# Graph network on one core: edge rows sorted by source in three passes, each pass summed beside the next one's scatter

## What was changed

The 1664 tiles are cut into passes of 768, 512 and 384. Each pass has its own order by source and its own stretch of `rows_by_src` (55, 39 and 31 chunks of 16 tiles, 125 in all). When a pass has landed, its chunks are read back and summed, two after each chunk of picks, while the next pass is picked and scattered; only the 31 chunks of the last pass are summed after the scatters, by the old loop. In the overlapped sums VectorE alone builds the key one-hots, TensorE zeroes the banks by a product with zeros, and VectorE adds to `Y`. The pad tiles are now two for each block and pass (2 x 294), with one register load for each in place of two, and 46 fixed ones, written in four transfers. The ranks by source are counted for a group of four tiles together (99 columns, accumulated over four products, in place of 396), and the place within the group is added afterwards in `positions`. The step tables are transposed by TensorE and go through memory in two plain transfers, in place of five scattered ones; the digits for the counts are taken from the packed edges three turns later.

The diff, cut to its core:

```diff
+PASSES = (768, 512, 384)
+NPASS = len(PASSES)
+PADS = EPAD - E
+USED = [n + BLOCKS for n in PASSES[:-1]] + [(PASSES[-1] * P - PADS) // P + BLOCKS]
+SCHUNKS = [-(-(n + BLOCKS) // CH) for n in PASSES]
+FIRST_C = [sum(SCHUNKS[:z]) for z in range(NPASS)]
+TILES_BY = [sum(PASSES[:z + 1]) for z in range(NPASS)]
+OV = FIRST_C[-1]
+FCH = SCHUNKS[-1]
+FBODIES = FCH // RSLOTS
+ALLC = OV + FCH
+SUMS = ALLC * CH
+SS = -(-SUMS // P)
+ROWS_D = SUMS * P
+
+
+def pick_phases():
+
+    plan, at = [(0, 1, None, 0)], 1
+    for z in range(NPASS - 1):
+        a = -(-(-(-(TILES_BY[z] + BLOCKS) // CH)) // 2)
+        plan.append((at, a, None, 0))
+        s, n = FIRST_C[z], SCHUNKS[z]
+        plan.append((a, a + 1, s, 4))
+        full = n // 4
+        plan.append((a + 1, a + full, s + 4, 4))
+        at = a + full
+        if n % 4:
+            plan.append((at, at + 1, s + full * 4, n % 4))
+            at += 1
+    plan.append((at, PAIRS, None, 0))
+    return [p for p in plan if p[1] > p[0]]
+
+
+PICK_PHASES = pick_phases()
+D_OWN = NPASS * DW
+D_BLK = D_OWN + NPASS * NLO
+D_COL = D_BLK + NPASS * DROWS
+T_BLOCK, T_SLOT, T_NEED, T_PICK, T_END = 0, SB, 32, 32 + SB, 64
+TABR = T_END + G
...
+        def own_blocks(slot):
+            return blk1h[:, slot, :].rearrange("p (q b) -> p q b", q=G)
+
+        def rank_before(slot):
+
+            for q in range(G):
+                m = nc.tensor.matmul(rank_ps, before_b[:, :], own_blocks(slot)[:, q, :], start=False, stop=True,
+                                     skip_group_check=True)
+            return m
+
...
+        def rows_used(r):
+
+            return 16 * len(range(r, OV, 2)) if r < 2 else 0
+
+        def rows_turn(s, k):
+
+            return (s - k) * 8 + 16 
+
+        def pick_loop(engine, body):
+
+            for a, b, s0, n in PICK_PHASES:
+                def pair(j):
+                    for k in range(2):
+                        sums = [((j - a) * 4 + s0 + i, (s0 + i) % 2) for i in range(2 * k, min(2 * k + 2, n))] if n else []
+                        body(j, k, sums, s0 if j is a and k == 0 and s0 in FIRST_C else None)
+                if b - a == 1:
+                    pair(a)
+                else:
+                    with engine.Fori(a, b) as j:
+                        pair(j)
 
 
...
+            def tables_out():
+                sp.wait_ge(S("tables_kept"), 1)
+                sp.dma_start(tables_d, tables_i[:, :]).then_inc(S("row_out_d"), 16)
+                sp.dma_start(needs_d, needs_i[32:32 + SB, :]).then_inc(S("row_out_d"), 16)
+
...
+            sp.wait_ge(S("lastrow_set"), 1)
+            fixed = 0
+            for z in range(NPASS):
+                for c in range(USED[z] // CH, SCHUNKS[z]):
+                    q = max(0, USED[z] - c * CH)
+                    sp.dma_start(rows_d.rearrange("(c p k) w -> c p k w", p=P, k=CH)[FIRST_C[z] + c][:, q:CH, :],
+                                 const("pad").unsqueeze(1).to_broadcast([P, CH - q, RW])).then_inc(S("pads_out"), 16)
+                    fixed += 16
+            wait(sp, "pads_out", fixed)
+
+            def pad_tile(a, b):
+
+                t = sp.value_load(lastrow[0:1, a, ds(b, 1)], min_val=0, max_val=ROWS_D - CH * P + CH - 1)
+                sp.dma_start(rows_d[ds(t, P, CH), :], const("pad")).then_inc(S("pads_out"), 16)
+
+            def pad_tiles(b):
+
+                sp.wait_ge(S("pads_out"), b * 32 + fixed)
                 plain(sp)
-                for a in range(two):
-                    c = sp.value_load(lastrow[0:1, a, 0, ds(b, 1)], min_val=0, max_val=CHUNKS - 1)
-                    q = sp.value_load(lastrow[0:1, a, 1, ds(b, 1)], min_val=0, max_val=CH - 1)
-                    sp.dma_start(flat_v[ds(c, 1), :, ds(q * RW, RW)].rearrange("a p w -> (a p) w"), const("pad")) \
-                        .then_inc(S("pads_out"), 16)
+                for a in range(2):
+                    pad_tile(a, b)
 
...
+            with sp.Fori(1, padded // RGROUPS) as j:
...
+            def landed(z):
+                for r in range(RGROUPS):
+                    sp.wait_ge(S(f"ring_dma{r}"), GATHERED + TILES_BY[z] // (RGROUPS * G) * G * 16)
+
+            def srows_in(s, k):
+                sp.dma_start(srows[k].rearrange("p a w -> p (a w)"), rows_v[ds(s, 1), :, :].rearrange("a p w -> (a p) w")) \
+                    .then_inc(S(f"rows_in{k}"), 16)
 
...
+            def feed(j, k, sums, first):
+                c = j * 2 + k
+                if first is not None:
+                    z = FIRST_C.index(first)
+                    landed(z)
+                    for s, h in ((first, first % 2), (first + 1, 1 - first % 2)):
+                        wait(sp, "sum_done", (s - 1) * GPC)
+                        srows_in(s, h)
+                if not (isinstance(c, int) and c + 2 >= CHUNKS):
+                    sp.wait_ge(S("pick_oh"), (c + 1) * GPC)
+                    loc_in(c + 2, k)
+                for s, h in sums:
+                    after = [FIRST_C[z + 1] for z in range(NPASS - 1) if isinstance(s, int) and s < FIRST_C[z + 1]]
+                    if not (isinstance(s, int) and s + 2 >= after[0]):
+                        sp.wait_ge(S("sum_done"), (s + 1) * GPC)
+                        srows_in(s + 2, h)
+
+            pick_loop(sp, feed)
 
 
             sp.wait_ge(S("picked"), GROUPS)
...
-            with sp.Fori(1, BODIES) as j:
+            with sp.Fori(1, FBODIES) as j:
                 for r in range(RSLOTS):
-                    sp.wait_ge(S("sum_done"), ((j - 1) * RSLOTS + r + 3) * GPC)
+                    sp.wait_ge(S("sum_done"), ((j - 1) * RSLOTS + r + 3) * GPC + OV * GPC)
                     rows_in(j * RSLOTS + r, r)
-            for r in range(CHUNKS - BODIES * RSLOTS):
-                sp.wait_ge(S("sum_done"), ((BODIES - 1) * RSLOTS + r + 3) * GPC)
-                rows_in(BODIES * RSLOTS + r, r)
+            for r in range(FCH - FBODIES * RSLOTS):
+                sp.wait_ge(S("sum_done"), ((FBODIES - 1) * RSLOTS + r + 3) * GPC + OV * GPC)
+                rows_in(FBODIES * RSLOTS + r, r)
 
 
...
-                        vs.tensor_tensor(ranked[:, g % 2, :, :], rank_ps, blk1h[:, g, :, :], ALU.mult).then_inc(S("rank_read"), 1)
+                        own_ranks = ranked[:, g % 2, :].rearrange("p (q b) -> p q b", q=G)
+                        vs.tensor_tensor(own_ranks, rank_ps.unsqueeze(1).to_broadcast([P, G, NBK]), own_blocks(g), ALU.mult) \
+                            .then_inc(S("rank_read"), 1)
                         block_onehots(n + 1, (g + 1) % G)
                         dve.wait_ge(S("rank_read"), n + 1)
-                        vs.tensor_reduce(posE[:, ds(n * G, G)], ranked[:, g % 2, :, :].rearrange("p b q -> p q b"),
-                                         axis=AX.X, op=ALU.add)
+                        vs.tensor_reduce(posE[:, ds(n * G, G)], own_ranks, axis=AX.X, op=ALU.add)
...
+            def sum_keys(s, k, g):
+
+                if g == 0:
+                    dve.wait_ge(S(f"rows_in{k}"), rows_turn(s, k))
+                wait(dve, "sum_done", (s - 1) * GPC + g + 1)
+                vs.tensor_tensor(skeys[g].rearrange("p (q e) -> p q e", e=P),
+                                 srows[k][:, g * G:(g + 1) * G, KEY:KEY + 1].to_broadcast([P, G, P]),
+                                 iota_f.unsqueeze(1).to_broadcast([P, G, P]), ALU.is_equal).then_inc(S("key_oh_v"), 1)
+
+            def sum_add(s, g, offs):
+
+                n = s * GPC + g
+                dve.wait_ge(S("sum_done"), n + 1)
+                wait(dve, "bank_free", n)
+                yb = Y[:, ds(offs[g], 512)]
+                vs.tensor_tensor(yb, yb, bank(GPC + g), ALU.add).then_inc(S("bank_free"), 1)
+
+            def picks_and_sums(j, k, sums, first):
+                offs = [group_offsets(s, sumrow, (regs, regs_o)[i]) for i, (s, h) in enumerate(sums)]
+                layer1_pick(j, k)
+                for i, (s, h) in enumerate(sums):
+                    for g in range(GPC):
+                        sum_keys(s, h, g)
+                        if i:
+                            sum_add(sums[0][0], g, offs[0])
+                for g in range(GPC if sums else 0):
+                    sum_add(sums[-1][0], g, offs[-1])
+
+            dve.wait_ge(S("steprow_in"), 96)
+            pick_loop(dve, picks_and_sums)
 
 
...
+            def overlapped_sum(s, h):
+
+                step_offsets(s, sumrow)
+                for g in range(GPC):
+                    pe.wait_ge(S("key_oh_v"), s * GPC + g + 1)
+                    wait(pe, "bank_free", (s - 1) * GPC + g + 1)
+                    mm(bank(GPC + g), zeros_b[:, 0:P], zeros_b[:, :], start=True, stop=True)
+                    for q in range(G):
+                        o = bank(GPC + g)[:, 0:P] if q == 0 else ps[:, GPC + g, ds(rel(g, q), P)]
+                        m = mm(o, srows[h][:, g * G + q, 0:F], skeys[g][:, q * P:(q + 1) * P],
+                               start=False, stop=True, skip_group_check=True)
```

(162 more changed lines are left out.)

249 lines of the change are left out of this document (118 added, 131 removed).

## The computation

```python
h = relu(layernorm(x))
msg = (h @ W_msg.T + b_msg)[src] + edge_embed[edge_type]
x = x + gru(segment_sum(msg, dst), h)
h = relu(layernorm(x))
agg = segment_sum(h[dst], src)            # layer 1: x[col] summed at row
h2 = ((1 + eps) * h + agg) @ W1.T + b1
x = x + relu(batchnorm(h2)) @ W2.T + b2
```

## The kernel as it stood

| | us |
|---|---|
| median of 3 runs | 5349.2 |
| range of the runs | 5348.45 to 5352.87 |
| profiled execution, its own time | 5349.66 |
| its span in the profile | 5347.6 |
| busy: TensorE / VectorE / ScalarE / GpSimd | 3274.7 / 2292.4 / 1980.9 / 3598.4 |
| GpSimd gathers (1664), busy | 1579.2 |
| GpSimd scatters (1664), busy | 1622.9 |

### Its profile

One profiled execution on the slowest core, in us unless ns is written; L12 is line 12 of the kernel. 1 busy time (PEld: TensorE's weight loads), 2 busy tenths in 40 slices (PEclk: granted clock), 3 DMA queues, 4 the chain that ended last, 5 costly groups with the idle time before them and its releaser, 6 DMA issues.

```text
span 5347.6 us, 85416 instructions
## 1 busy us (share of the span) xinstructions
PE 3274.7 (61%) x19135; PEld 2587.5 (48%) x19136; DVE 2292.4 (43%) x4114; ACT 1980.9 (37%) x4206; POOL 3598.4 (67%) x3971
## 2 busy tenths in 40 slices
PE   2577778777777777788444444444444444277776
PEld 2455555555555555566433333333333333267774
DVE  6656566666666666458101010111010101067774
ACT  3433333333333333335322222222222222178886
POOL 1566677777777777731677777777777777765661
PEclk8777788888888888678655555555555555599999
DMA  7322222222222222222222222222222222166664
GB/s 120 79 72 72 72 65 53 53 53 53 53 53 53 53 53 53 53 57 57 93 81 82 82 82 82 82 82 82 78 82 82 82 82 82 63 225 221 224 222 125
DMA packets 259865, 466.49 MB, mean 87 GB/s; under 512 B 74728, under 2 KB 177238, under 8 KB 245690
## 3 DMA queue, kind: packets, MB, share of 16 engines
q0 software_dynamic: 106944, 226.05, 15.0%
q1 hardware_dynamic: 152826, 239.47, 14.2%
HBM read 315.00 MB, written 150.27 MB: 87 GB/s over the span
## 4 chain that ended last, share of the span: by engine, by line
POOL 52%; issue 24%; PE 10%; SPq 5%; DMA 5%; DVE 3%; ACT 1%; POOLq 1%; DVEq 0%; ACTq 0%
POOL rows_by_src L572 30%; POOL sb_ring L542 21%; PE ps L1521 8%; DMA rows_by_src<-sb_cf 3%; SPq L374 2%; SPq L375 2%; SPq L376 1%; DMA tile_group_ends<-sb_smalls 1%; PE ps L1549 0%; PE ps L1534 0%; POOL sb_oh L557 0%; DVE sb_stepE L858 0%; DVE sb_smalls L837 0%; ACT sb_oh L807 0%; PE ps L1368 0%
## 5 line engine op out<-in xcount | busy, mean ns | idle before, releaser
L572 POOL DMA_INDIRECT rows_by_src<-sb_ring,sb_idxslot x1664 | 1622.9, 975 | 556.9 <-issue 505.3
L542 POOL DMA_INDIRECT sb_ring<-msg_table,sb_idxslot x1664 | 1579.2, 949 | 568.0 <-issue 497.5
L1493 PE MATMUL ps<-sb_H,sb_oh 128*128 x3520 | 878.1, 431 | 1208.4 <-ACT ps L746 1169.0
L1493 PEld LDWEIGHTS ps<-sb_H,sb_oh 128*128 128x128 f32 x3520 | 762.6, 321 | 1324.1 <-issue 1324.0
L1196 DVE TENSOR_SCALAR sb_oh<-sb_oh,sb_cf 128x512 f32<-128x512 bf16 x440 | 215.7, 491 | 1850.5 <-PE ps L1493 1846.3
L1368 PE MATMUL ps<-sb_ring,sb_oh 128*128 x3520 | 699.9, 346 | 251.8 <-SPq L383 248.8
L668 ACT CAST sb_counts<-ps 54x512 bf16<-54x512 f32 x440 | 254.4, 578 | 1366.1 <-PE ps L1382 1317.6
L1368 PEld LDWEIGHTS ps<-sb_ring,sb_oh 128*128 128x128 f32 x3520 | 583.0, 233 | 341.6 <-issue 299.3
L752 ACT CAST sb_ring<-sb_skeyE 128x4 f32 (+1 forms) x416 | 82.1, 197 | 1546.7 <-DMA rows_by_src<-sb_ring,sb_idxslot 1546.0
L1521 PE MATMUL ps<-sb_oh,sb_H 128*128 128x128 f32 x3520 | 432.8, 282 | 182.9 <-issue 114.8
L1521 PEld LDWEIGHTS ps<-sb_oh,sb_H 128*128 128x128 f32 x3520 | 412.6, 191 | 203.2 <-issue 136.7
(11 more groups left out here) (214 smaller groups left out, 4011.2 us busy)
## 6 DMA issues: line engine op xcount, KB each, us to landing
sb_H<-rows_by_src SPq DMA_DIRECT2D x110, 1088.0 KB, 5.0
sb_oh<-step_targets SPq DMA_DIRECT2D x110, 512.0 KB, 3.7
sb_ring<-msg_table,sb_idxslot POOLq DMA_INDIRECT x1664
rows_by_src<-sb_ring,sb_idxslot POOLq DMA_INDIRECT x1664
rows_by_src<-sb_cf SPq DMA_DIRECT2D x198, 68.0 KB
msg_table<-sb_oh SPq DMA_DIRECT2D x14, 448.0 KB, 3.2
sb_oh<-in_x SPq DMA_DIRECT2D x49, 128.0 KB, 2.1
x_after_layer<-sb_H SPq DMA_DIRECT2D x49, 128.0 KB, 1.9
```

The source lines that it names most:

```text
L542: pool.indirect_dma_start(out=ring[:, r * G + q, 0:F], out_offset=None, in_=table_d[:, :], in_offset=bass.IndirectOffsetOnAxis(ap=idxslot[ ...
L572: pool.indirect_dma_start(out=rows_d[:, :], out_offset=bass.IndirectOffsetOnAxis(ap=idxslot[:, h, g * G + q:g * G + q + 1], axis=0), in_=r ...
L1493: m = mm(picked_ps[:, ds(slot, P)], pick[g][:, q * P:(q + 1) * P], H[:, ds(off, P)], start=False, stop=True, skip_group_check=True)
```

## Expected

It took the sum stage after the scatters as setting the end, with GpSimd pacing the overlapped scatters: 5349 - 395 + 30 - 45 + 15 - 35 = 4919 us, predicted as 4920, between 4860 and 5040 us.

## On the chip

Change in run time: -7.3%.

| | before | after |
|---|---|---|
| median, us | 5348.8 | 4959.0 |
| range, us | 5345.7 to 5352.9 | 4950.2 to 4963.9 |
| ratio, 95% interval | | 0.927 (0.926 to 0.928) |
| span of the profiled execution, us | 5347.6 | 4959.7 |

The account below looks back on a forecast made before the run.

Parts of the forecast that it names:

- a scatter's pace beside VectorE's work: Scatters with sums beside them: GpSimd was taken to need 1.28 us a scatter, 19 us for a chunk's 15 edge tiles.
- TensorE's count: Sums beside the scatters: a pair's 96 matmuls at 0.25 us, 24 us, plus 16 zeroing ones at an estimated 0.4 us.
- The sum stage, 79 chunks of 5.0 us, 395 us: After the scatters: 31 of 110 chunks stay, so 79 at 5.0 us each leave the path that sets the end.
- GpSimd keeps the pace beside the scatters: Overlapped stretch: GpSimd needs 39 us a pair of pick chunks; TensorE's and VectorE's work both fit under that.
- 30 us for bubbles: Overlapped stretch: 30 us charged because TensorE picks and sums in turn and both wait for VectorE.
- TensorE's work for a pair: Pair with four sum chunks: 96 matmuls, 24 us, and 16 zeroings at 0.4 us, said to fit under 39 us.
- Pads: 45 us won back, 15 lost: SyncE queue beside the gathers: one register load a pad wins back 45 us; 46 fixed pad tiles lose 15 us.
- Tables, 35 us: Step tables: transpose and two plain transfers replace the 36.62 us transfer and 8 us of issue, saving 35 us.
- The strongest way to the other side: Half pairs run serially, 28 us instead of 19 (430 us), and pads cost another 115 us: about 5464 us; slower 0.05.

## Looking back

### Why the prediction was right, and where it was off

The prediction was 4920 us, between 4860 and 5040; measured were 4959 us, a ratio of 0.927 (0.926 to 0.928). The main cause of the outcome is the overlap: 79 chunks fewer are summed after the last scatter, and from there to the end it is 269.5 us instead of 663.2. With all chunks summed after the scatters and the rest of the change kept, the kernel took 5341.2 us, the time of the kernel before (5341.1): the overlap carries all of the gain. Two of the prediction's steps did not hold, though: one, a scatter's pace beside VectorE's work, cost 55 us; the other, TensorE's count, did no harm, by an estimate below, only because the granted clock rose.

- **The sum stage, 79 chunks of 5.0 us, 395 us.** Right: 393.7 us. With the overlap taken away, the 94 chunks that went back to the end took 4.98 us each.
- **GpSimd keeps the pace beside the scatters; 30 us for bubbles.** GpSimd did keep the pace: its idle time there was only the 0.30 us ahead of each scatter. But the stretch of the scatters grew by 85.3 us and not by 30, and for a reason that the prediction had not counted. It charged TensorE's and VectorE's waits and took a scatter's 1.28 us as fixed. VectorE's key builds read two operands from SBUF; a scatter that starts while they run is held until they end. Four of them stand in a row in each of the 48 half pairs (the picks of one chunk with their sum chunks), and the scatters that met such a row took 1.8 us more per row on average. With one of the operands in PSUM (other keys come out, but counts, sizes and waits are the same) the longest scatter fell from 3.6 to 1.31 us and the kernel to 4878.4 us, 74 us less by the ratios. The scatters then took 2135.2 us, 6 more than with no sums beside them (2128.9), so little of the 30 us for bubbles came. With the read-back cut to a sixteenth the kernel took 4955.9 us against 4952, so the memory traffic is not what holds the scatters. The Trainium skill, page "SBUF — State Buffer", section "Who interferes with whom", says that a VectorE instruction with two SBUF inputs contends with a GpSimd instruction that reads SBUF, and one with at most one SBUF input, outside the 2-port performance modes, does not. The traces agree: scatters, which read their indices from SBUF, were held by the builds with two SBUF operands, whereas the adds to `Y`, of the same 0.68 us but with one operand in PSUM, leave them at 0.97 us. The same section infers that a `tensor_tensor` does not stall the making of a DMA's descriptors by GpSimd; here the indirect transfer as a whole was held, by up to 2.6 us, and no run shows whether the reading of its indices waited or the making of its descriptors.
- **TensorE's work for a pair (two chunks of picks and four sum chunks: 96 products and 16 zeroings) fits under 39 us at the slow clock.** Wrong, and not seen in the time by luck. The prediction took 0.25 us a product, but that is one record's share, and a product has two (3520 records for the 1760 picks of before). By the same rows 96 products take 96 x 0.51 = 49 us at 1.2 GHz, and with 6 us for the zeroings some 55 us a pair, above the 39 that GpSimd needs. It fitted because the clock did not stay there: in the windows with sums TensorE was granted 0.81 to 0.88 of its 2.4 GHz, against 0.50 with scatters alone, and was busy 70 to 77 of 100 us. The prediction gave no reason to count on that. An estimate from the stretch of 3600 to 4100 us, 366 us busy at 0.83 granted: at 0.50 the same work would have wanted some 610 us in that stretch of 500, and TensorE would have set the pace.
- **Pads: 45 us won back, 15 lost.** The mechanism was right, the net of 30 us too small: the gathers took 50.3 us less. Of the 15 us for the fixed pads some 5 came: after's gathers take 5.0 us more than those of the kernel before with only the new form of the pads. In the kernel before, SyncE's queue handled a group with two pads in 5.6 us where GpSimd needs 5.0. With that new form alone, the kernel before took 5287.8 us, 53 us less. The reason given, the number of register loads, was only part of it: with the second load put back in the kernel after, a group took 4.95 us and the kernel 12 us more, not the some 150 expected of the loads. The rest of the 5.6 us is the longer address sum and the slower landing (about 1.9 against 1.58 us); the two were not tried apart, nor why the pad lands quicker.
- **Tables, 35 us.** 23.8 us came: the 36.6 us transfer is gone, and the chain to the first gather runs through the normalisation turns and the packed edges instead (a 7.7 us transfer).
- **The strongest way to the other side**, half pairs of 28 us in place of 19 because picks, keys, sums and adds run in turn. It did not come: a half pair took 15 scatters of 1.085 + 0.30 us, some 21 us, with GpSimd waiting for nobody. By the estimate above, at the slow clock TensorE's work alone would have made it some 27 us, so it was nearer than the prediction thought.

In sum: -393.7 + 85.3 - 50.3 - 23.8 - 5.4 = -387.9 us, the difference of the two spans. The prediction's terms made -430: it missed 55 us at the scatters and 11 at the tables, and 20 more at the pads and 5 ahead of the first scatter went the other way, so that part of the closeness is errors that cancel.

### What to carry to other kernels

Work that fills idle engines beside a bottleneck is free only if it leaves the bottleneck's own instructions alone: compare their durations, not only their waits. Beside indirect transfers issued by GpSimd, keep VectorE's operations to one SBUF operand (here the second operand of the keys cost 74 us of 4952; how to build right keys without it was not tried), or at least do not put several with two in a row. And a queue that only writes padding can pace the main loop if both must pass one program: 0.6 us too many in a group of 5 us cost 53 us.

### What the runs showed of the hardware

- A scatter held by the key builds ends 0.84 us after a build has ended; this holds for all 50 over 1.3 us. When it meets a row of four it takes up to 3.6 us in place of 0.97: in all but two cases it was not let in between builds that follow on each other.
- The picks' own one-hots (a one-input operation, bf16 in and float32 out, both in SBUF) also lengthen scatters a little. In the kernel before, 187 of the 670 scatters that overlap one took over 1.0 us, the longest 1.22; of the others none took over 0.984.
- The smaller number of columns for the ranks brought no time. From 1000 to 1500 us TensorE was granted 0.83 of its clock before and 0.66 after, and was busy 387.5 and 378.4 us; GpSimd ran 404 instructions in each. With the new pads alone the grant is 0.84, so the pads are not what lowered it.
